# State products of a recurrent layer split into two halves of 64 output features

### What is the reference?

```python
def step(c, xt):
    ft = sigmoid(xt @ wf.T + c @ uf.T + bf)
    it = sigmoid(xt @ wi.T + c @ ui.T + bi)
    gt = tanh(xt @ wc.T + c @ uc.T + bc)
    c = ft * c + it * gt
    return (c, None)
c_final, _ = lax.scan(step, c0, x)          # 128 steps, one for each sequence
h = tanh(einsum('tbi,oi->tbo', x, wo) + c_final @ uo.T + bo)
x = layernorm(x + h)
```

### What was edited?

Each state product becomes two, with 64 output features each: the first writes partitions 0 to 63 of its gate, the second partitions 64 to 127. At the end, units 0, 1 and 2 of the output layer get the state's part by a direct product with the state and their bias by a product of their own; before, only unit 0 did, and the rest added a rounded sum of both. How many tiles of a unit VectorE scales instead of ScalarE is set anew, above all for the last four units; for units 14 and 16 VectorE makes the scale's bias. The written orders ahead of the loop and behind it are new on all engines; the loop bodies keep theirs. A few waits are dropped or moved.

```diff
 def gate_matmul(g, k):
-    return pe.matmul(gate(g, k), gate_u[:, g, :], state[:], start=False, stop=True, skip_group_check=True)
+    for half in HALVES:
+        mm = pe.matmul(gate(g, k)[half, :], gate_u[:, g, half], state[:], start=False, stop=True,
+                       skip_group_check=True)
+    return mm
...
-ON_DVE = [0, 1] + [n % 2 for n in range(len(UNITS) - 4)] + [1, 1]
+ON_DVE = [n % 2 for n in range(len(UNITS) - 4)] + [1, 2, 1, 2]
+BY_DVE = [14, 16]
+BY_POOL = [n for n in range(len(UNITS) - 1) if n not in BY_DVE]
...
 def tokens1():
+    pe.wait_ge(bo_in, 16)
     tokens(1)
+    pe.matmul(tiles(OUT_Z[1], 1), ones_row[:], each_tile(bo_row[:], 1), start=False, stop=False, skip_group_check=True)
...
+def state_direct1():
+    pe.matmul(tiles(OUT_Z[1], 1), state2[:].rearrange("p a b -> p (a b)"), each_tile(out_u[:], 1),
+              start=False, stop=True, skip_group_check=True).then_inc(f_z, 1)
...
 step3_gates(31)
+tokens1()
 out_bias_row()
-tokens1()
-state_direct()
+state_direct0()
+state_direct1()
+state_direct2()
 state_sum()
+tokens3()
 tokens4()
-tokens3()
...
-for n in range(1, 5):
+for n in range(3, 5):
     state_part(n)
...
+def scale_bias(n):
+    t0, k = UNITS[n]
+    if n in BY_DVE:
+        dve.wait_ge(f_rs, n + 1)
+        dve.scalar_tensor_tensor(e_nb[:, t0:t0 + k], e_mv[:, t0:t0 + k, 0], -1.0, e_rs[:, t0:t0 + k],
+                                 ALU.mult, ALU.mult).then_inc(f_nbv, 1)
```

More of the change, by code:

```diff
@@ L469, in tokens1 @@
             def tokens1():
+                pe.wait_ge(bo_in, 16)
                 tokens(1)
+                pe.matmul(tiles(OUT_Z[1], 1), ones_row[:], each_tile(bo_row[:], 1), start=False, stop=False, skip_group_check=True)
             def tokens2():
+                pe.wait_ge(bo_in, 16)
                 tokens(2)
+                pe.matmul(tiles(OUT_Z[2], 2), ones_row[:], each_tile(bo_row[:], 2), start=False, stop=False, skip_group_check=True)
             def tokens3():
@@ L864, in _ @@
             second_layer1(2)
+            pe.wait_ge(bias1_v, 5)
+            turn_features0(4)
+            retention_scores(1)
             turn_u(3)
-            retention_scores(1)
             turn_features1(4)
-            turn_features0(4)
             step1_cand(0)
+            step1_gates(0)
+            retention_output(1)
             pe.wait_ge(nlo_v, 4)
             retained_values(2)
-            retention_output(1)
-            step1_gates(0)
+            keys(2)
+            pe.wait_ge(featT1_a, 5)
+            first_layer0(3)
             attention_scores0(4)
             attention_scores1(4)
-            first_layer0(3)
-            keys(2)
             step2_cand(0)
             step2_gates(0)
+            pe.wait_ge(k_a, 3)
+            project_vqk0(5)
             attend0(4)
+            pe.wait_ge(rv_a, 3)
             attend1(4)
             turn_x1(2)
-            pe.wait_ge(k_a, 3)
-            project_vqk0(5)
+            first_layer1(3)
             pe.wait_ge(x2_v, 2)
@@ L1021, in _ @@
             project_vqk1(29)
+            pe.wait_ge(x1T_a, 27)
+            turn_x2(25)
             step3_cand(24)
@@ L1035, in _ @@
             step0_gates(25)
+            turn_u(28)
+            retention_scores(26)
             turn_features1(29)
             turn_features0(29)
-            retention_scores(26)
+            pe.wait_ge(rw_v, 27)
+            keys(27)
+            retention_output(26)
+            step1_cand(25)
             pe.wait_ge(nlo_v, 29)
             retained_values(27)
[L1041 to L1044, removed]
             step1_gates(25)
             attention_scores0(29)
-            keys(27)
             attention_scores1(29)
-            pe.wait_ge(relu01_a, 29)
-            first_layer1(28)
             turn_x1(27)
+            first_layer0(28)
+            pe.wait_ge(k_a, 28)
+            project_vqk0(30)
             step2_cand(25)
@@ L1075, in _ @@
             step0_cand(26)
-            turn_u(29)
             step0_gates(26)
             second_layer1(28)
+            turn_u(29)
+            retention_scores(27)
             pe.wait_ge(bias1_v, 31)
             turn_features0(30)
+            step1_cand(26)
+            step1_gates(26)
+            retention_output(27)
+            turn_features1(30)
+            keys(28)
             pe.wait_ge(nlo_v, 30)
             retained_values(28)
[L1083 to L1086, removed]
             attention_scores0(30)
-            retention_output(27)
-            keys(28)
+            pe.wait_ge(featT1_a, 31)
+            first_layer0(29)
+            step2_cand(26)
             attention_scores1(30)
-            step2_cand(26)
             step2_gates(26)
-            first_layer0(29)
-            attend0(30)
             pe.wait_ge(k_a, 29)
             project_vqk0(31)
+            turn_x1(28)
+            attend0(30)
             pe.wait_ge(rv_a, 29)
             attend1(30)
-            turn_x1(28)
-            pe.wait_ge(relu01_a, 30)
             first_layer1(29)
+            pe.wait_ge(x1hi_a, 29)
+            turn_x2(27)
+            project_z0(31)
             step3_cand(26)
-            project_z0(31)
             step3_gates(26)
[L1105 to L1108, removed]
             pe.wait_ge(relu23_a, 30)
             project_z1(31)
-            pe.wait_ge(x2hi_a, 28)
-            second_layer0(29)
+            pe.wait_ge(u11_v, 31)
+            project_vqk1(31)
             pe.wait_ge(bias0_v, 32)
             queries(28)
+            second_layer0(29)
+            second_layer1(29)
             gates_of_x_lo(27)
-            second_layer1(29)
             gates_of_x(27)
@@ L1126, in _ @@
             step1_gates(27)
+            pe.wait_ge(nlo_v, 31)
+            retained_values(29)
             keys(29)
@@ L1577, in _ @@
             squares0(3)
+            relu23(1)
+            squares1(3)
+            keep_values1(3)
+            features0_q(3)
             ctx_high(1)
-            relu23(1)
-            features0_q(3)
-            squares1(3)
             features0_k(3)
-            keep_values1(3)
             x_high(4)
@@ L1589, in _ @@
             keep_features1(3)
+            keep_rv(1)
             keep_keys(1)
[L1591 removed]
             relu01(2)
+            keep_values0(4)
+            x1_high(1)
+            keep_x1T(1)
             squares0(4)
[L1594 to L1596 removed]
             relu23(2)
+            x2_high(0)
             keep_x2T(0)
[L1599 to L1600 removed]
+            keep_values1(4)
             squares1(4)
[L1602 removed]
             features0_q(4)
@@ L1605, in _ @@
             features1_q(4)
-            x_high(5)
             tanh_in0(0)
             features1_k(4)
+            tanh_forget0(0)
             tanh_cand0(0)
-            tanh_forget0(0)
+            ctx_high(2)
             n_high(3)
+            x_high(5)
+            keep_features1(4)
+            tanh_in1(0)
+            tanh_cand1(0)
             keep_features0(4)
-            keep_features1(4)
-            tanh_cand1(0)
-            keep_rv(2)
-            tanh_in1(0)
             tanh_forget1(0)
             keep_keys(2)
+            relu01(3)
+            keep_rv(2)
             tanh_in2(0)
+            ctx_high(3)
             tanh_cand2(0)
             tanh_forget2(0)
+            keep_x1T(2)
             x1_high(2)
-            relu01(3)
-            keep_x1T(2)
+            squares0(5)
+            relu23(3)
+            tanh_cand3(0)
             keep_values0(5)
-            squares0(5)
-            tanh_cand3(0)
-            relu23(3)
             x2_high(1)
+            tanh_in3(0)
             keep_x2T(1)
-            ctx_high(3)
-            tanh_in3(0)
             tanh_forget3(0)
+            keep_values1(5)
+            squares1(5)
             features0_q(5)
-            squares1(5)
-            keep_values1(5)
             features0_k(5)
+            features1_q(5)
             tanh_cand0(1)
-            features1_q(5)
             tanh_in0(1)
@@ L1652, in _ @@
             tanh_forget1(22)
+            keep_keys(24)
             keep_rv(24)
-            keep_keys(24)
+            tanh_cand2(22)
             relu01(25)
             tanh_in2(22)
-            tanh_cand2(22)
             tanh_forget2(22)
+            x1_high(24)
+            keep_x1T(24)
+            keep_values0(27)
+            squares0(27)
             ctx_high(25)
-            squares0(27)
-            keep_values0(27)
-            keep_x1T(24)
-            x1_high(24)
             relu23(25)
@@ L1731, in _ @@
             x2_high(25)
+            keep_x2T(25)
+            keep_values1(29)
+            tanh_cand3(24)
             tanh_in3(24)
-            tanh_cand3(24)
+            tanh_forget3(24)
             squares1(29)
-            tanh_forget3(24)
-            keep_values1(29)
-            ctx_high(27)
             features0_q(29)
-            n_high(28)
+            features0_k(29)
             features1_q(29)
-            features0_k(29)
             features1_k(29)
-            x_high(30)
```

(237 more changed lines are left out.)

450 lines of the change are left out of this document (217 added, 233 removed).

### Where does the old version spend its time?

One profiled execution on the slowest core, in us unless ns is written; L12 is line 12 of the kernel. 1 busy time (PEld: TensorE's weight loads), 2 busy tenths in 40 slices (PEclk: granted clock), 3 DMA queues, 4 the chain that ended last, 5 costly groups with the idle time before them and its releaser, 6 DMA issues.

```text
span 551.3 us, 13946 instructions
## 1 busy us (share of the span) xinstructions
PE 530.3 (96%) x4123; PEld 498.2 (90%) x4123; DVE 462.0 (84%) x1846; ACT 440.8 (80%) x1395; POOL 322.2 (58%) x592
## 2 busy tenths in 40 slices
PE   7999999999999999999999999999999999999980
PEld 5789999999999999999999999999999999987870
DVE  4689898888888888888889888888889889864696
ACT  5587788888888888888888888888878887764497
POOL 1156566566666666556566666565655666671386
PEclk9999999999999999999999999999999999999995
DMA  5111111110111111111110111110101010100034
GB/s 200 40 32 56 40 40 30 39 30 18 38 38 38 38 38 38 38 38 29 38 31 17 38 38 29 38 48 29 49 23 48 21 40 11 39 2 2 11 144 153
DMA packets 21636, 23.49 MB, mean 43 GB/s; under 512 B 2401, under 2 KB 19426, under 8 KB 21474
## 3 DMA queue, kind: packets, MB, share of 16 engines
q1 hardware_dynamic: 21602, 23.08, 13.7%
HBM read 18.88 MB, written 4.19 MB: 42 GB/s over the span
## 4 chain that ended last, share of the span: by engine, by line
PE 89%; ACT 4%; DVE 3%; DMA 1%; POOL 1%; issue 1%; SPq 0%; POOLq 0%; DVEq 0%
PE gate_banks L407 14%; PE bank L401 8%; PE bank L402 8%; PE bank L403 8%; PE bank L684 5%; PE bank L650 5%; PE gate_banks L667 4%; PE banks L576 3%; PE banks L535 3%; PE banks L543 3%; PE banks L583 3%; PE bank L702 3%; PE banks L694 3%; PE banks L550 3%; PE bank L412 3%; PE bank L514 2%
## 5 line engine op out<-in xcount | busy, mean ns | idle before, releaser
L407 PE MATMUL gate_banks<-state,gate_u 128*128 128x64 f32 x768 | 101.4, 266 | 0.5 <-DVE state L2112 0.3
L407 PEld LDWEIGHTS gate_banks<-state,gate_u 128*128 128x128 f32 x768 | 97.3, 191 | 3.4 <-DVE state L2112 1.1
L2889 POOL TENSOR_TENSOR x_lo<-x1T,x_hi 128x256 fp32r<-128x256 f32 x32 | 23.6, 737 | 40.4 <-ACT x1T L1351 35.8
L1954 DVE TENSOR_SCALAR x<-bank,mv,rstd 128x128 f32<-128x128 f32 x128 | 44.1, 401 | 1.8 <-POOL rstd L2877 0.9
L401 PE MATMUL bank<-sw_hi,x_lo 128*128 128x512 f32 x96 | 41.1, 428 | 0.4 <-ACT feat L1432 0.4
L2901 POOL TENSOR_TENSOR x_lo<-x2T_all,x_hi 128x256 fp32r<-128x256 f32 x32 | 23.6, 736 | 29.3 <-ACT x_hi L1381 28.3
L401 PE MATMUL bank<-n_hi,sw_lo 128*128 128x256 f32 x128 | 39.1, 305 | 0.0
L402 PE MATMUL bank<-sw_lo,x_hi 128*128 128x512 f32 x96 | 37.9, 394 | 0.0
L403 PE MATMUL bank<-sw_hi,x_hi 128*128 128x512 f32 x96 | 37.7, 393 | 0.0
L403 PE MATMUL bank<-n_hi,sw_hi 128*128 128x256 f32 x128 | 35.8, 280 | 0.0
L402 PE MATMUL bank<-n_lo,sw_hi 128*128 128x256 f32 x128 | 35.7, 279 | 0.0
(11 more groups left out here) (219 smaller groups left out, 1977.2 us busy)
## 6 DMA issues: line engine op xcount, KB each, us to landing
xT<-x_cols SPq DMA_DIRECT2D x32, 128.0 KB, 2.2
x_attn<-x_rows SPq DMA_DIRECT2D x32, 128.0 KB, 2.0
x_mlp<-x_rows SPq DMA_DIRECT2D x32, 128.0 KB, 2.1
ctxT<-ctx_cols SPq DMA_DIRECT2D x32, 128.0 KB, 2.0
out<-x_all SPq DMA_DIRECT2D x14, 256.0 KB, 2.0
wts<-weights SPq DMA_DIRECT2D x1, 1285.0 KB, 7.5
out<-x_all SPq DMA_DIRECT2D x4, 128.0 KB, 1.7
con<-consts SPq DMA_DIRECT2D x1, 320.0 KB, 4.9
```

Of the source, the lines that this page charges most:

```text
L407: return pe.matmul(gate(g, k), gate_u[:, g, :], state[:], start=False, stop=True, skip_group_check=True)
L1954: ins = dve.tensor_scalar(dst[:, t, :], src[t] if isinstance(src, list) else src[:, t, :], mv[n][:, t, 0:1], rstd[n][:, t:t + 1], ALU.subt ...
L2889: pool.tensor_tensor(x1_lo[:], x1T[:], x1_hi[:].bitcast(F32), ALU.subtract).then_inc(x1lo_p, 1)
```

### How fast was the old version?

| | before |
|---|---|
| median of 3 runs | 554.77 us |
| the profiled execution | 553.09 us, span 551.3 us |
| TensorE matmul busy | 530.3 us (96%) |
| TensorE weight load busy | 498.2 us (90%) |
| VectorE, ScalarE, GpSimd busy | 462.0, 440.8, 322.2 us |
| TensorE busy, 40 to 440 us | 400.0 of 400 us |
| TensorE busy, 515 to 551.3 us | 20.4 of 36.3 us |

### What happened to the run time?

The kernel now needs 1.3% more time.

The changed kernel takes 562.12 us, the median of four runs (561.67 to 564.1), against 554.88 us for the kernel before: the ratio is 1.0129, 95% interval 1.0103 to 1.0155. The change made the kernel slower by 1.3%. The prediction was 544 us.

What follows compares the result with a forecast made beforehand. TensorE's stream of weight loads and matmuls was taken to bound the long middle of the kernel. 554.8 less 8 (state products) less 3 (end) gave about 544 us, range 520 to 578.

Steps and rivals of the forecast that it cites:

- about 0.06 us a pair: State products: two half passes run side by side, loads included, in some 0.06 us, against about 0.10 per full pass.
- 0.2 us for changing over and back: State products: each group pays about 0.2 us for TensorE going to the halves and back, making a group 0.56 us.
- The 0.06 us that a group was to gain: State products: a group takes 0.56 us, 0.06 less than now; over 128 groups 8 us gained.
- One stay for each of 128 groups: State products: 4 steps in each of 32 blocks make 128 groups, each paying the changeover once; 8 us gained.
- The new order, counted as nothing: Both ends of the kernel: the new written order was counted as costing or gaining nothing.
- The end, counted as 3 us: After the recurrence: three units fed directly from the state and three scalings moved to VectorE save 3 us.
- The strongest other side: State products: halves' loads take turns, changing over adds 26 us, less 3 at the end: 578 us; slower by over 1%: 0.32.

### Why was the prediction wrong?

**The main cause.** With nothing changed but the state products in halves the kernel took 559.99 us, 5.1 of the 7.2 us that the whole change lost. In the loop a block took 15.13 us with halves and 15.02 with whole products, with the old order at the ends as with the new. A group of three products, six passes, becomes six pairs of half passes, a pair being one pass of either half. It gains by the pairs and pays for TensorE's stay on the halves, that is for going to them from full-width products and back, and the price is the larger: a group ends up 0.03 us longer, which over the 84 groups of the steady loop makes 2.3 us. Nine of the 128 groups (six in the changed kernel's order) are torn: they have another full-width product between their own products, so they are two stays. Such a group loses 0.37 us, the nine together 3.3. Some of this comes back at the end: from block 31 on, the kernel with the split alone takes 0.6 us less than before.

**What held.** The prediction said that the path is TensorE's stream, that passes with 64 moving columns are set by their weight loads, and that the two halves of the columns run side by side at about 0.06 us a pair. They start 0.01 us apart, and pairs follow each other at 0.058 us; a full pass takes 0.102 in the mean of a group of six. So six pairs gain 6 x (0.102 - 0.058) = 0.26 us a group. The Trainium skill, "TensorE: Matmul & The Clock Gate", section "LDWEIGHTS (loading the stationary operand)", states that a load takes its columns divided by 1.2, in ns, which by estimate is 107 ns for 128 columns and 53 for 64. Both distances lie within a tenth of that, if the two halves' loads run at the same time.

**The step that failed: 0.2 us for changing over and back.** It was taken from a product with one row, from its first pass to the start of the next product, and that leaves two parts out. What it covers came out smaller: from its first half pass to the next product a group took 0.50 us, where the prediction had 0.56. But going in is not in it: a group of halves starts 0.31 us after the start of a two-pass product where a whole one starts after 0.22, 0.09 us. Nor is the product behind, whose four passes take 0.49 us instead of 0.44. Inside, the second pair starts 0.11 us after the first and the next product 0.16 us after the last pair, instead of 0.058 each. Together 0.09 + 0.05 + 0.10 + 0.05 = 0.29 us, and by the loop's period 0.26 + 0.03 = 0.29 too. The 0.06 us that a group was to gain became a loss of 0.03. Across the change no weights are loaded ahead: a load that starts 0.11 us before its matmul among full-width products starts together with it on both sides of the halves. The Trainium skill, "TensorEngine Tiling (Array Packing)", section "Tiling Modes", states that changing the tiling mode drains TensorE while the tiles of one mode work independently. The trace agrees with both: no load runs ahead across the change, and the two halves' passes start 0.01 us apart.

The price is one for a stay, however many half passes it holds. With every product issued twice, halves took 601.3 us and whole products 637.7. With groups torn in two, each of two parts a stay of its own, halves took 600.2 us and whole products 577.4. Stays of 2, 4, 6, 8 and 12 pairs changed the time by +0.24, +0.13, +0.03, -0.08 and -0.30 us each: 0.35 us for a stay, less 0.053 for a pair. The 0.29 above is the same price, counted against the mean full pass of a group of six (0.102 us); behind the first of a group, full passes follow each other at 0.111.

**One stay for each of 128 groups.** This count failed too. The traces have 137 stays in the old order and 134 in the changed kernel's, because of the torn groups, and a torn group loses 0.37 us where the others lose 0.03.

**The new order, counted as nothing.** With the products whole and all else changed the kernel took 557.02 us, 2.15 us above the one before. Its last seven blocks ahead of the end take 2.0 us longer (100.72 against 98.73), spread over many short delays of which none stands out; which moves make them was not tried apart. The split alone also lost 2.4 us in those seven blocks. Of their 28 groups 21 are one stay, most at 0.03 us, and seven are torn, most at 0.37: at these 35 stays the trace has 2.8 us more, and between them 0.3 less.

**The end, counted as 3 us.** It gave 1.2 by the spans from the last state to the end (35.6 against 36.8 us). That is the end's own doing: it is 35.6 too with the products whole in the new order, and 36.8 with the split alone. The first three units' tanh came early, but the wait moved to the fourth unit: ScalarE stood idle there for 1.89 us, before 1.88 us ahead of the second. Behind it the chain goes on as before, through ScalarE's scales and tanh in turn.

**The strongest other side** was that the halves' loads take turns, at 578 us. The time did end on that side, but not for that reason: no taking of turns is in the trace.

**A reading of the two profiles to be careful with.** Their spans differ by 9.1 us, the measured times by 7.2. In the first 13 us alone, with the same products, these two executions differ by 3.0 us, see the last section.

### What carries over to other kernels?

Splitting a product over TensorE's columns pays by the number of half passes that follow each other without a full-width product between them: here a pair gains 0.053 us and a stay costs 0.35, so six pairs still lose, eight win, and the even point is near seven. So count the stays in the written order, and not the groups: nine torn groups cost more here (3.3 us) than the 84 groups of the loop that are one stay each (2.3). When a change of shape is priced from a trace, take the distance from the last pass ahead of it to the second product behind it, not from its own first start. And a busy share that falls (weight load 90% to 85%) is no gain where the engine's own order is the path.

### What did the runs show of the hardware?

The half passes do not start in the order of the kernel's text: it has the product of the first half, with both its passes, ahead of that of the second, and the trace has the second half's first pass 0.01 us after the first half's first and 0.10 us before its second.

TensorE's clock rose at different times in executions in which TensorE's products up to there are the same: from about 12.3 us on in the changed kernel, 9.6 in the split alone and at the latest 7.1 in the kernel before, after waits for the weights of 2.0, 1.1 and 1.5 us. Products with 512 columns follow each other back to back at 0.43 us (1.2 columns a ns, its lower level of 1.2 GHz) and then at 0.23 (2.2, its higher one of 2.4 GHz), in the changed kernel, the split alone, and the kernel before:

```profile
11.38 0.63 PE L404 MATMUL banks<-sw_lo,x_hi 128*128 128x512 f32 x1
11.81 0.60 PE L405 MATMUL banks<-sw_hi,x_hi 128*128 128x512 f32 x1
```

```profile
8.79 0.63 PE L401 MATMUL bank<-sw_hi,x_lo 128*128 128x512 f32 x1
9.22 0.57 PE L402 MATMUL bank<-sw_lo,x_hi 128*128 128x512 f32 x1
9.63 0.40 PE L403 MATMUL bank<-sw_hi,x_hi 128*128 128x512 f32 x1
```

```profile
7.13 0.40 PE L401 MATMUL bank<-sw_hi,x_lo 128*128 128x512 f32 x1
7.37 0.40 PE L402 MATMUL bank<-sw_lo,x_hi 128*128 128x512 f32 x1
```

The granted clock reads 1.00 of full speed in all three stretches, so only the spacing tells. With the same code up to there, block 0 is reached at 31.44 us by the split alone and at 30.32 by the kernel before: 1.1 us that no change of code made. In the changed kernel the last of the twelve products of this kind starts at 12.72 us, in the kernel before at 9.71, and TensorE's written order is the same up to there. So of the 3.4 us by which the changed kernel's profile is behind at block 0, 3.0 were there before its new order of products began.
